# Attention in a two-layer tower: minus the maximum as a 49th row of the stacked queries and keys, in place of a matmul with a selection matrix

## The chip, the cores and the metric

The kernel runs on one core of one Trainium2 chip (trn2). The metric is the device time of one execution in microseconds (us), as the median of several; lower is better. TensorE (PE) multiplies, VectorE (DVE), ScalarE (ACT) and GpSimd (POOL) compute elementwise, SyncE (SP) issues DMAs. Work of the engines is ordered by semaphores: each engine runs its instructions in order, and a wait holds all that is queued behind it.

## What is computed

A tower of two layers over 16 sequences of 256 tokens, 128 features: a token embedding, a recurrent mixing layer with an expert layer, then attention with a second expert layer. The change lies in the attention, which in the reference is:

```python
Q = jnp.einsum('bsd,hde->bhse', x, Wq) + bq[None, :, None, :]
K = jnp.einsum('bsd,hde->bhse', x, Wk) + bk[None, :, None, :]
V = jnp.einsum('bsd,hde->bhse', x, Wv) + bv[None, :, None, :]
scores = jnp.einsum('bhqe,bhke->bhqk', Q, K) * (1.0 / math.sqrt(D_HEAD))
attn = jax.nn.softmax(scores, axis=-1)
out = jnp.einsum('bhqk,bhke->bhqe', attn, V)
concat = out.transpose(0, 2, 1, 3).reshape(B, S, H * d)
return jnp.einsum('bsd,de->bse', concat, Wo) + bo
```

x is the layer norm of h, with 8 heads of 16 features. What comes out is added to h, and a norm, a router (two of eight experts per token) and the experts follow.

## The kernel before

**Layout.** The tokens are 32 tiles of 128, worked in NC = 8 chunks of CH = 4 tiles. A chunk holds two sequences (b = 0, 1); the attention numbers them n = 2i + b, 16 in all. Queries and keys are kept as a high and a low 16-bit part. For every head they are stacked as 48 rows (three products of 16 features: high by high and the two mixed ones), in the buffer `QK`: the heads of even place lie on partitions 0 to 47, those of odd place on 64 to 111 (QB = 64; `par` is 0 or 1), so that one matmul over 48 rows gives a score of nearly 32-bit accuracy. `QK[buf]` has 8 groups of 512 columns, 0 to 3 for the queries of four heads, 4 to 7 for the keys. It is filled by DMA (`stack_rows`) from `stack_dram`, where `HL` (the high and low parts) is written first.

**Two passes of scores.** For the softmax each sequence's scores are made twice. `queries` makes them with the queries on the partitions; VectorE takes the negated maximum of each query over all keys (`maxima` there, TENSOR_REDUCE, line 1401) into `nm`, a tile of 128 queries by two halves q by 128 columns, of which 8 are used. `keys` makes them with the keys on the partitions, as the weighted sum needs them, and there minus the maximum has to be added along the columns. Before, this is a second matmul into the same columns: `maxima(n)` on TensorE transposes `nm` (two 32-bit transposes into bank 7, line 1830), ScalarE copies the result to `nmT` (line 909), and `less_maximum` multiplies it with `sel`, a matrix of zeros and ones that picks one head's row. ScalarE then does exp (`exponentials`, line 916) into `PT`, and `weigh` multiplies by the values, with a column of ones for the sums.

**The order.** It is written out by hand. In `chunk`, for each b and for p = 0 to 3, TensorE does `scores`: keys of sequence n and queries of n + 1 in turn, par 0 then par 1, into banks 0, 1 and 2, 3. Where the next queries lie in the next chunk (b = 1, p = 0) it does `scores_k` and then `scores_q`. Between the steps lie the rest of sequence n - 1 (`turn_sums`, `turn_back`, `output`), the norm, projection and values of later chunks (`norm_chunk`, `project`, `values`), and the router of chunk i - 1 (`route_pe`, `count_pe`). After step 3 come `weigh(0)`, the transposes of the maxima of n + 1, and `weigh(1)`.

VectorE's order per chunk is: maxima of n + 1 at each p; `divide(n - 1)` at p = 0; `places` at b = 0, p = 0 (the counts, on whose end TensorE's `values` waits by s_qp); `residual` at p = 2; the low parts `low` at b = 0, p = 2 and 3; `norm_attended(i - 1)` (statistics) at b = 0, p = 3; `combine` and further statistics at b = 1, p = 1 and 2; `routed_attended(i - 1)` (the choice of experts) at b = 1, p = 3. From the statistics GpSimd makes the norm's constants, ScalarE applies them (`norm_apply`, line 943), and TensorE transposes the result (`norm_pe`, line 1527).

**Semaphores at the change:** a_mx counts maxima (two per p), a_ntr the transposes of the maxima, a_nte the copies of them (TensorE waits for it ahead of step 0), a_sc and a_sk the finished queries and keys, a_ex the exponentials, a_stk the filled stacks. `after(engine, s, k)` waits until s has been counted k times. At the start of the attention VectorE does `combine` and statistics for chunks 0 and 1, the low parts, the maxima of sequence 0, then `combine(2, 2)` and its statistics.

## Time and profile before

| | us |
|---|---|
| median of 3 runs | 921.41 |
| lowest, highest | 920.23, 922.01 |
| the profiled execution | 923.52 |
| its span | 921.7 |

Busy shares of the span, from the first part of the page: TensorE 71%, VectorE 64%, GpSimd 54%, ScalarE 43%; the weight loads, which overlap the matmuls, 53%. The attention lies between about 490 and 738 us of the span, the two expert layers before and behind it. Two parts of the profile matter here. The chain that ended last is followed back from the last instruction, at each step to what released it, so an engine that is busy beside the chain doesn't count in it. The timelines of the engines, laid side by side over one chunk, show which engine waits for which at each point. A busy share says little in this stage, since the engines hand small pieces to each other.

### The profile page before, as it was taken

The page shows a single profiled execution, that of the slowest core. Times are in us where ns is not written, and L with a number is a line of the kernel's source. Part 1 is how long each engine was busy: PE and PEld are TensorE (multiplying, and loading weights), DVE is VectorE, ACT ScalarE, POOL GpSimd, SP SyncE. Part 2 cuts the span into 40 slices and gives each one's busy share as a digit, 9 for nine tenths or more (in the row PEclk, how much of TensorE's full clock was granted, in tenths as well). Part 3 has the DMA queues.
Part 4 walks back from the last instruction along what each step waited for, and adds up shares of the span by engine and source line. Part 5 has one row for each costly group of instructions (what it writes and reads, how often), then busy time and mean ns, then how long its engine had stood idle before and what let it go on. Part 6 is the DMA issues. An engine that isn't in the chain of part 4 may idle for free.

```text
span 921.7 us, 20146 instructions
## 1 busy us (share of the span) xinstructions
PE 653.3 (71%) x5788; PEld 486.0 (53%) x5789; DVE 593.2 (64%) x1648; ACT 397.0 (43%) x828; POOL 497.0 (54%) x712
## 2 busy tenths in 40 slices
PE   2989776776504999999944688877888815998700
PEld 2768453443303888888942345554555414887600
DVE  3468699779752777776742668777666443776516
ACT  1345434223511555555532465666555412555500
POOL 6789590166782676764542213544443462777740
PEclk9989998677556999999986698899787756999955
DMA  6599999311414232212124311122220002333234
GB/s 211 150 334 308 301 291 304 132 38 38 143 43 144 57 100 56 55 54 56 43 64 133 115 47 58 64 65 69 69 63 22 27 32 69 97 96 95 65 104 177
DMA packets 63291, 101.09 MB, mean 110 GB/s; under 512 B 10330, under 2 KB 43870, under 8 KB 62464
## 3 DMA queue, kind: packets, MB, share of 16 engines
q1 hardware_dynamic: 50784, 73.40, 26.1%
q0 software_dynamic: 11696, 26.32, 9.0%
q10 hardware_dynamic: 752, 0.66, 0.4%
q8 instruction: 29, 0.48, 0.2%
q14 instruction: 30, 0.25, 0.1%
HBM read 77.19 MB, written 59.31 MB: 148 GB/s over the span
## 4 chain that ended last, share of the span: by engine, by line
PE 51%; DVE 17%; issue 14%; POOL 10%; ACT 3%; DMA 3%; SPq 1%; DVEq 1%; ACTq 0%; POOLq 0%
PE PS L1487 38%; PE PS L1716 8%; POOL region L468 3%; POOL ybuf L656 2%; PE PS L1527 2%; POOL xbuf L619 2%; PE PS L1685 2%; DVE early L1401 2%; DVE work L1160 2%; DVE h L1310 2%; DMA ybuf<-work 1%; DVE work L1150 1%; DVE work L1153 1%; DVE work L1157 1%; ACT xn L835 1%
## 5 line engine op out<-in xcount | busy, mean ns | idle before, releaser
L656 POOL DMA_INDIRECT ybuf<-work x160 | 172.5, 1078 | 113.8 <-ACT work L882 70.3
L619 POOL DMA_INDIRECT xbuf<-xrow,pos x128 | 136.7, 1068 | 143.0 <-DVE pos L1221 91.5
L1487 PE MATMUL PS<-work,region 128*128 128x256 bf16 (+1 forms) x1472 | 162.3, 340 | 0.0
L869 ACT ACTIVATE work<-PS 128x512 f32<-128x512 f32 x120 | 71.6, 597 | 158.3 <-PE PS L1487 158.3
L1285 DVE TENSOR_TENSOR work<-work,PS 128x512 f32<-128x512 f32 x120 | 82.5, 687 | 70.6 <-PE PS L1487 61.1
L1487 PEld LDWEIGHTS PS<-work,region 128*128 (+1 forms) x1472 | 107.7, 108 | 30.1 <-issue 11.5
L1401 DVE TENSOR_REDUCE early<-PS 128x2 f32<-128x512 f32 x128 | 83.1, 685 | 49.3 <-PE PS L1487 48.2
L1716 PE MATMUL PS<-region,work 128*128 x1440 | 101.0, 221 | 5.5 <-ACT work L882 4.6
L1716 PEld LDWEIGHTS PS<-region,work 128*128 128x128 bf16 x1440 | 88.4, 98 | 12.8 <-issue 8.9
L1290 DVE TENSOR_TENSOR work<-work 128x512 bf16<-128x512 f32 x120 | 87.5, 729 | 1.8 <-ACT work L873 1.7
L1487 PE MATMUL PS<-early 128*128 128x256 f32 x280 | 77.4, 411 | 7.9 <-DVE early L1071 4.5
L916 ACT ACTIVATE work<-PS 128x512 f32<-128x512 f32 x128 | 69.4, 593 | 24.6 <-PE PS L1487 24.2
L1685 PE MATMUL PS<-idb,early 128*128 128x128 bf16 x320 | 32.2, 225 | 66.8 <-issue 33.2
L1527 PE MATMUL PS<-sh_sb,xn 128*128 128x128 f32 x128 | 26.2, 341 | 71.4 <-ACT xn L943 27.3
L873 ACT ACTIVATE work<-work 128x512 bf16<-128x512 f32 x120 | 74.7, 623 | 0.3 <-DVE work L1285 0.3
L1487 PE MATMUL PS<-region 48*128 48x256 f16 x512 | 65.8, 305 | 10.6 <-DVE early L1401 5.4
L1487 PEld LDWEIGHTS PS<-early 128*128 128x128 f32 x280 | 53.0, 204 | 22.3 <-DVE early L1071 5.3
L1271 DVE COPY work<-PS 128x512 bf16<-128x512 bf16 x80 | 33.6, 420 | 45.6 <-PE PS L1685 45.6
L1487 PE MATMUL PS<-work,xT 128*128 128x256 bf16 x480 | 61.0, 279 | 0.0
L1310 DVE SCALAR_TENSOR_TENSOR h<-region,wts,h 128x128 f32<-128x128 f32 (+1 forms) x128 | 37.1, 352 | 35.6 <-SPq L428 32.5
L1527 PEld LDWEIGHTS PS<-sh_sb,xn 128*128 128x128 f32 x128 | 18.0, 172 | 77.5 <-ACT xn L943 27.6
L1685 PEld LDWEIGHTS PS<-idb,early 128*128 128x128 bf16 x320 | 21.2, 100 | 70.6 <-issue 68.8
(324 smaller groups left out, 1212.6 us busy)
## 6 DMA issues: line engine op xcount, KB each, us to landing
xbuf<-blank SPq DMA_DIRECT2D x2, 16640.0 KB, 95.0
early<-xbuf SPq DMA_DIRECT2D x80, 130.0 KB
region<-ybuf SPq DMA_DIRECT2D x32, 256.0 KB, 4.8
region<-stack_dram SPq DMA_DIRECT2D x90, 64.0 KB, 2.2
region<-w SPq DMA_DIRECT2D x2, 2048.0 KB, 13.9
stack_dram<-HL SPq DMA_DIRECT2D x15, 256.0 KB, 2.1
region<-w POOLq DMA_DIRECT2D x3, 1024.0 KB, 5.6
ybuf<-work POOLq DMA_INDIRECT x160
```

The costliest lines, as they stand in the source:

```text
L619: pool.indirect_dma_start(flat, bass.IndirectOffsetOnAxis(ap=pos[:, t, k:k + 1], axis=0), xra[:, t, 2 * k:2 * k + SENT], None).then_inc(s_ ...
L656: pool.indirect_dma_start(ybuf, bass.IndirectOffsetOnAxis(ap=dest[:, n, a:a + 1], axis=0), ysb[:, n % 4, a, :], None, bounds_check=2 * CAP ...
L869: act.activation(sg[:, j % 2, :], bank[2 * (j % 2)], ACT.Silu).then_inc(f_sg, 1)
L873: act.activation(hh[:, (j - 1) % 4, :, :].rearrange("p c n -> p (c n)"), h32[:, (j - 1) % 2, :], ACT.Copy).then_inc(f_hh, 1)
L916: act.activation(PT[:, p % 2, s:s + 2, :].rearrange("p s n -> p (s n)"), bank[par], ACT.Exp, scale=DH ** -0.5).then_inc(a_ex, 1)
L1285: dve.tensor_tensor(h32[:, j % 2, :], sg[:, j % 2, :], bank[2 * (j % 2) + 1], ALU.mult).then_inc(f_hm, 1)
L1290: dve.tensor_tensor(hl[:, (j - 1) % 4, :, :].rearrange("p c n -> p (c n)"), h32[:, (j - 1) % 2, :], hh[:, (j - 1) % 4, :, :].rearrange("p ...
L1401: dve.tensor_reduce(heads, PS[:, first + par, :].rearrange("p (c n) -> p c n", c=2), AX, ALU.max, negate=True).then_inc(a_mx, 1)
L1487: return pe.matmul(o, lhsT, rhs, start=first, stop=last)
L1527: last = pe.transpose(dest[:, j * P:(j + 1) * P], xn[:, j, :], IDN)
L1685: last = pe.transpose(o[:, at:at + P], xs[:, j // per, t, 2 + a * P:2 + (a + 1) * P], idb[:, :])
L1716: last = pe.matmul(bank[6 + m][:, tw], x[:, j % 4, c, tw], w, start=(q == c == t == 0 and w is w_hi and x is hh), stop=(q == per - 1 and c ...
```

## The change

Minus the maximum becomes one more row of the stacks. Row 0 of each half (partitions 0 and 64) holds, on the keys' side, ones; on the queries' side zeros while `queries` reads them, and minus the maximum while `keys` does. The stacks move down by one partition, and each matmul contracts 49 rows. `less_maximum`, `sel` and `nmT` go: 256 matmuls. For this

- `nm` gets four columns blocks of 128 per half q, in 16 bits; a head's value lies in column 0 or 64 of a block, and TensorE transposes 8 blocks of 16 bits per sequence with a 16-bit identity `idh` (copied once at the start) in place of two of 32 bits, so that partition 0 holds the 1024 values of the even heads and partition 64 those of the odd ones;
- ScalarE copies partition 0 into row 0 of the queries, and VectorE partition 64 (`second_row`): a new wait on a_ntr and a new instruction in VectorE's order, behind the maxima of p = 3, in b = 0 behind `norm_attended`, in b = 1 ahead of `routed_attended`; for sequence 0 ahead of `combine(2, 2)`;
- TensorE waits for both copies ahead of step 0;
- VectorE writes ones to the keys' rows once (four memsets of 1 x 2048), ahead of the first low parts, and each first half of a stack brings two DMAs of zeros for the queries' rows, ahead of the others in SP's queue (a_rd now counts 14 DMAs per chunk instead of 12).

```diff
+            if w == 0:
+                for par in range(2):
+                    eng.dma_start(QK[buf][QB * par:QB * par + 1, 0:4, :], zeros[par].unsqueeze(0)).then_inc(a_rd, 16)
...
+        def maximum_row(n, par):
+
+            return QK[n // 2 % 2][QB * par:QB * par + 1, 0:4, (n % 2) * T:(n % 2 + 1) * T]
+
+        def turned_maxima(par):
+
+            return bank[7][QB * par:QB * par + 1, :].bitcast(F16).rearrange("p (g n) -> p g n", g=4)
...
-                act.activation(nmT[:, :], bank[7][:, 0:256], ACT.Copy).then_inc(a_nte, 1)
+                act.activation(maximum_row(n, 0), turned_maxima(0), ACT.Copy).then_inc(a_nte, 1)
...
+            def second_row(n):
+
+                after(dve, a_ntr, n + 1)
+                dve.tensor_copy(maximum_row(n, 1), turned_maxima(1)).then_inc(a_nte, 1)
...
+                        if p == 3 and not (b and last):
+                            second_row(n + 1)
                         if b == 1 and p == 3 and not first:
                             routed_attended(i - 1)
...
+            after(dve, f_y, units_of(0)[1])
+            for buf in range(2):
+                for par in range(2):
+                    dve.memset(QK[buf][QB * par:QB * par + 1, 4:8, :], 1.0)
...
-                    after(pe, a_nte, n + 1)
+                    after(pe, a_nte, 2 * n + 2)
                 for par in range(2):
                     after(pe, a_ex, 8 * n + 2 * p + par - 1)
                     after(pe, a_mx, 8 * n + 8 + 2 * p + par - 1)
                     keys(n, buf, b, p, par, 0)
                     queries(n + 1, buf_q, 1 - b, p, 1 - par, 0, 2)
-                    less_maximum(p, par, 0)
+                    keys(n, buf, b, p, par, 1).then_inc(a_sk, 1)
                     queries(n + 1, buf_q, 1 - b, p, 1 - par, 1, 2).then_inc(a_sc, 1)
-                    keys(n, buf, b, p, par, 1)
-                    less_maximum(p, par, 1).then_inc(a_sk, 1)
...
+                o = bank[7].bitcast(F16)
                 for q in range(2):
-                    last = pe.transpose(bank[7][:, q * P:(q + 1) * P], nm[:, q, :], IDN)
+                    for g in range(4):
+                        at = (2 * g + q) * P
+                        last = pe.transpose(o[:, at:at + P], nm[:, q, g, :], idh[:, :])
```

VectorE at the end of a chunk's second half (b = 1, p = 3) and the begin of the next, before; the maxima (L1401) are followed by the routing of the previous chunk (L1194 to L1204) and the next maxima, `divide` (L1407, L1409) and `places`:

```order
L1401 TENSOR_REDUCE early<-PS 128x2 x2
L1194 TENSOR_TENSOR xrow<-xn,xrow 128x4x128
L1174 COPY lg<-PS 128x32
L1178 MAX mx<-lg 128x8 x4
L1183 MAX_INDEX ix<-mx,lg 128x8 x4
L1187 COPY topv<-mx 128x8
L1188 CAST topc<-ix 128x8
L1200 TENSOR_TENSOR early<-cn,topc 128x64
L1204 TENSOR_TENSOR mk<-early 128x32
L1401 TENSOR_REDUCE early<-PS 128x2 x2
L1407 RECIPROCAL work<-PS 128x16
```

And now (`region` is where QK lies):

```order
L1410 TENSOR_REDUCE nm<-PS 128x2 x2
L1416 COPY region<-PS 1x4x256
L1203 TENSOR_TENSOR xrow<-xn,xrow 128x4x128
L1183 COPY lg<-PS 128x32
L1187 MAX mx<-lg 128x8 x4
L1192 MAX_INDEX ix<-mx,lg 128x8 x4
L1196 COPY topv<-mx 128x8
L1197 CAST topc<-ix 128x8
L1209 TENSOR_TENSOR early<-cn,topc 128x64
L1213 TENSOR_TENSOR mk<-early 128x32
L1410 TENSOR_REDUCE nm<-PS 128x2 x2
L1421 RECIPROCAL work<-PS 128x16
```

The copy stands between the maxima and the routing. TensorE at the end of a first half, before, from the last projection over `weigh(0)`, the transposes (L1830) and `weigh(1)` to step 0 of the second half:

```order
L1487 MATMUL PS<-xnF,wqk_sb 128x512
L1487 MATMUL PS<-work,region 32x256 x8
L1830 MATMUL PS<-sh_sb,early 128x128 x2
L1487 MATMUL PS<-work,region 32x256 x8
L1487 MATMUL PS<-region 128x256
L1487 MATMUL PS<-early,sel 128x256
```

And now:

```order
L1508 MATMUL PS<-xnF,wqk_sb 128x512
L1508 MATMUL PS<-work,region 32x256 x8
L1845 MATMUL PS<-idh,nm 128x128 x8
L1508 MATMUL PS<-work,region 32x256 x8
L1508 MATMUL PS<-region 128x256 x8
L1868 MATMUL PS<-sh_sb,work 128x128 x4
```

The transposes are 8 instead of 2 at the same place, and step 0 has 8 matmuls in one piece, where the matmuls with `sel` stood between those of `region` (four of them in each step).

## Rows read from the trace of the kernel before

The chip and its engines are named as in the profile: PE, DVE, ACT, POOL. Times are us from the start of the span.

**Rows 1.** The page, part 4: the chain that ended last, by engine.
```profile
PE 51%; DVE 17%; issue 14%; POOL 10%; ACT 3%; DMA 3%; SPq 1%; DVEq 1%; ACTq 0%; POOLq 0%
```

**Rows 2.** Windows: us, busy us and count per engine, PEclk, DMA share, GB/s.
```profile
646.00:654.00 8.00, 8.00 (x57) 5.08 (x55) 5.64 (x21) 3.65 (x8) 6.37 (x11) 0.50 0.17 48
724.00:733.00 9.00, 9.00 (x71) 5.50 (x70) 2.90 (x19) 3.92 (x9) 2.56 (x3) 0.50 0.08 26
```

**Rows 3.** Timeline, TensorE: step 0 and the norm, second half of chunk 4.
```profile
639.90 0.29 PE L1487 MATMUL PS<-region 48*128 48x256 f16 x2
...
645.35 1.09 PE L1527 MATMUL PS<-sh_sb,xn 128*128 128x128 f32 x4 [2.09 <-issue]
```

**Rows 4.** Timeline, TensorE: start, us, engine, line, operation, tiles, form.
```profile
625.51 0.28 PE L1487 MATMUL PS<-region 48*128 48x256 f16 x2
...
626.32 0.66 PE L1853 MATMUL PS<-sh_sb,work 128*128 128x128 f32 x4
...
646.37 0.39 PE L1487 MATMUL PS<-region 48*128 48x256 f16 x2
...
647.76 1.22 PE L1487 MATMUL PS<-early,work 128*128 128x128 f32 x4
```

**Rows 5.** The chain in order of time, chunk 3 to 4: start, us, what.
```profile
622.81 1.26 DVE early L1401 x2
...
626.87 1.28 DVE early L1401 x2
...
629.21 1.89 PE PS L1487 x20
...
633.34 5.24 PE PS L1487 x48
```

**Rows 6.** Timeline, TensorE, first expert layer: four transposes, what follows.
```profile
331.43 0.39 PE L1685 MATMUL PS<-idb,early 128*128 128x128 bf16 x4
331.65 1.47 PE L1487 MATMUL PS<-work,region 128*128 128x256 bf16 x12
```

**Rows 7.** Timeline, TensorE: transposes of the maxima, and `values`; [idle before].
```profile
624.12 0.44 PE L1830 MATMUL PS<-sh_sb,early 128*128 128x128 f32 x2 [0.40 <-DVE early L1401]
...
629.21 1.13 PE L1487 MATMUL PS<-early,xnF 128*128 128x128 f32 x8 [1.70 <-DVE cnt L1213]
...
653.70 0.69 PE L1830 MATMUL PS<-sh_sb,early 128*128 128x128 f32 x2
```

**Rows 8.** Groups of VectorE by form, the whole run: busy, mean ns.
```profile
L1271 DVE COPY work<-PS 128x512 bf16<-128x512 bf16 x80 | 33.6, 420 | 45.6 <-PE PS L1685 45.6
...
L1386 DVE MEMSET region<- 128x512 f32 x2 | 1.0, 485 | 0.1
...
L1246 DVE TENSOR_TENSOR early<-early,fac 1x320 f32<-1x320 f32 x2 | 1.0, 478 | 0.1
```

**Rows 9.** The page, part 5: ScalarE's exponentials.
```profile
L916 ACT ACTIVATE work<-PS 128x512 f32<-128x512 f32 x128 | 69.4, 593 | 24.6 <-PE PS L1487 24.2
```

**Rows 10.** Timeline, VectorE, chunks 4, 5 and 7; [idle before <-releaser].
```profile
639.01 0.86 DVE L1082 BATCH_NORM_STATS2 st<-h 128x6 f32<-128x128 f32 x4
640.02 0.38 DVE L1087 BATCH_NORM_AGGREGATE mv<-st 128x2 f32<-128x6 f32 x4
640.85 1.29 DVE L1401 TENSOR_REDUCE early<-PS 128x2 f32<-128x512 f32 x2 [0.45 <-PE PS L1487]
...
656.23 1.29 DVE L1401 TENSOR_REDUCE early<-PS 128x2 f32<-128x512 f32 x2 [0.74 <-PE PS L1487]
...
710.08 1.29 DVE L1401 TENSOR_REDUCE early<-PS 128x2 f32<-128x512 f32 x2 [1.39 <-PE PS L1487]
```

**Rows 11.** Timelines, start of the attention: VectorE, GpSimd, TensorE.
```profile
495.88 0.75 DVE L1391 SCALAR_TENSOR_TENSOR HL<-PS,bqk_sb,HL 128x512 f16<-128x512 f32 x1 [6.65 <-ACT HL L903]
...
513.29 2.30 DVE L1310 SCALAR_TENSOR_TENSOR h<-region,wts,h 128x128 f32<-128x128 f32 x8
...
517.25 0.23 POOL L680 TENSOR_SCALAR rq<-mv 128x4 f32<-128x4 f32 x1 [24.86 <-DVE mv L1087]
...
522.09 1.09 PE L1527 MATMUL PS<-sh_sb,xn 128*128 128x128 f32 x4 [2.95 <-issue]
```

More of the change, by code:

```diff
@@ L62, in build @@
 def build(nc, tok, table, vraw, dft, vecs, mixT, projw, scales, shifts, routers, w0, w1, wqk, bqk, wvo, rows, consts,
-          blank, out):
+          blank, zeros, out):
     with ExitStack() as ctx:
@@ L212, in build @@
         rows_sb = sb("rows_sb", [P, 2, P])
-        sel = sb("sel", [P, H, P], F16)
+        nm = sb("nm", [P, 2, 4, P], F16)
+        idh = sb("idh", [P, P], F16)
         QK = [region[:, 2, at:at + 2048].bitcast(F16).rearrange("p (g n) -> p g n", g=8) for at in (0, 2048)]
@@ L223, in build @@
         rz = part(5632, 2 * H, None)
-        nm = later(2 * P, F32, "p (q n) -> p q n", q=2)
-        nmT = later(P, F16)
         s_tok, s_in = sem("s_tok"), sem("s_in")
@@ L333, in stack_rows @@
                 for par in range(2):
-                    at = QB * par + c * DH
+                    at = QB * par + 1 + c * DH
                     eng.dma_start(QK[buf][at:at + DH, 4 * w:4 * w + 4, :], rows_[par]).then_inc(a_rd, 16)
+        def maximum_row(n, par):
+            return QK[n // 2 % 2][QB * par:QB * par + 1, 0:4, (n % 2) * T:(n % 2 + 1) * T]
+        def turned_maxima(par):
+            return bank[7][QB * par:QB * par + 1, :].bitcast(F16).rearrange("p (g n) -> p g n", g=4)
         def apart(eng):
@@ L356, in _ @@
             sp.dma_start(proj_sb[:, :, :], projw).then_inc(s_w, 16)
-            sp.dma_start(cn[:, :], consts[:, 0:CN]).then_inc(s_c2, 16)
-            sp.dma_start(sel[:, :, :], consts[:, CN:].bitcast(F16).rearrange("p (s n) -> p s n", s=H)
-                         ).then_inc(s_c2, 16)
+            sp.dma_start(cn[:, :], consts).then_inc(s_c2, 16)
             sp.dma_start(Wr[:, :, :], routers).then_inc(s_wr, 16)
@@ L411, in stack @@
                     stack_rows(sp, w, i % 2)
-                sp.wait_ge(a_rd, 192 * (i + 1))
+                sp.wait_ge(a_rd, 224 * (i + 1))
                 sp.sem_inc(a_stk, 1)
@@ L661, in _ @@
                 if c == 0:
-                    pool.wait_ge(s_c2, 32)
+                    pool.wait_ge(s_c2, 16)
                     pool.tensor_copy(xid[:, :, 0], ids[:, 0, :])
@@ L1010, in _ @@
             dve.tensor_copy(idb[:, :], IDN)
+            dve.tensor_copy(idh[:, :], IDN)
             dve.wait_ge(s_vr, 16)
@@ L1333, in split_dve @@
                                          ALU.subtract)
-            dve.wait_ge(s_c2, 32)
+            dve.wait_ge(s_c2, 16)
             dve.memset(one[:, :], 1.0)
@@ L1378, in _ @@
                     places(m - 1, m - 1)
-            dve.memset(nm[:, :, :], 0.0)
+            dve.memset(nm[:, :, :, :], 0.0)
             tables(0)
@@ L1399, in maxima @@
                     after(dve, a_sc, 8 * n + 2 * p + o + 1)
-                    heads = nm[:, p // 2, QB * par + 2 * (p % 2):QB * par + 2 * (p % 2) + 2]
+                    heads = nm[:, p // 2, 2 * (p % 2):2 * (p % 2) + 2, QB * par:QB * par + 1].rearrange("p c a -> p (c a)")
                     dve.tensor_reduce(heads, PS[:, first + par, :].rearrange("p (c n) -> p c n", c=2),
                                       AX, ALU.max, negate=True).then_inc(a_mx, 1)
+            def second_row(n):
+                after(dve, a_ntr, n + 1)
+                dve.tensor_copy(maximum_row(n, 1), turned_maxima(1)).then_inc(a_nte, 1)
             def divide(n):
@@ L1467, in _ @@
                     low(1, p)
+            second_row(0)
             combine(2, 2)
@@ L1588, in _ @@
             norm_pe(NC - 1)
-            pe.wait_ge(s_c2, 32)
+            pe.wait_ge(s_c2, 16)
             pe.wait_ge(s_wr, 16)
@@ L1772, in stack @@
             def stack(buf, which, g, par, b, at, w):
-                return QK[buf][QB * par:QB * par + 3 * DH, 4 * which + g, b * T + at:b * T + at + w]
+                return QK[buf][QB * par:QB * par + 3 * DH + 1, 4 * which + g, b * T + at:b * T + at + w]
             def queries(n, buf, b, p, par, c, first):
@@ L1784, in keys @@
                 return mm(PS[:, par, c * T:(c + 1) * T], stack(buf, 1, g, par, b, (p % 2) * P, P),
-                          stack(buf, 0, g, par, b, 0, T), True, False)
-            def less_maximum(p, par, c):
-                s = 4 * (p // 2) + 2 * par + c
-                r = slice(QB * par, QB * par + 3 * DH)
-                return mm(PS[:, par, c * T:(c + 1) * T], sel[r, s, :], nmT[r, :], False, True)
+                          stack(buf, 0, g, par, b, 0, T), True, True)
             def scores_q(n, buf, b, p, first=2, behind=0):
@@ L1807, in scores_k @@
                     for c in range(2):
-                        keys(n, buf, b, p, par, c)
-                        last = less_maximum(p, par, c)
+                        last = keys(n, buf, b, p, par, c)
                     last.then_inc(a_sk, 1)
@@ L1814, in scores @@
                 if p == 0:
-                    after(pe, a_nte, n + 1)
+                    after(pe, a_nte, 2 * n + 2)
                 for par in range(2):
@@ L1946, in constants @@
     tri = np.triu(ones, 1)
-    sel = np.zeros((P, H, P), np.float16)
-    for s in range(H):
-        sel[QB * (s // 2 % 2) + 2 * (s // 4) + s % 2, s] = 1
     token = np.arange(NT)[None, None, :] + NT * np.arange(P)[:, None, None]
     ids = (token + CAP * np.arange(2)[None, :, None]).reshape(P, -1).astype(np.int32).view(np.float32)
-    consts = np.concatenate([np.broadcast_to(head, (P, head.size)), tri, ids,
-                             sel.reshape(P, -1).view(np.float32)], 1)
+    consts = np.concatenate([np.broadcast_to(head, (P, head.size)), tri, ids], 1)
     blank = np.zeros((P, 8, ROW // 2), np.int32)
     blank[:, :, 0] = blank[:, :, P + 1] = NOWHERE
-    return {"consts": consts, "blank": blank.reshape(P, -1).view(np.float32), "shifts": shifts, "dft": dft,
+    return {"consts": consts, "zeros": np.zeros((2, 4, CW), np.float16), "blank": blank.reshape(P, -1).view(np.float32), "shifts": shifts, "dft": dft,
             "scales": np.ascontiguousarray(np.broadcast_to(sc, (P, 4, STEPS_B)))}
```

## Prediction

> **What bounds the kernel now.** I read the chain that ended last first: 51% of it is TensorE, 17% VectorE, 14% gaps between engines [rows 1]. In the attention (490 to 738 us) the chain changes its engine every few microseconds. It is a ring: TensorE makes scores, VectorE takes their maxima, TensorE transposes these, ScalarE brings them back, and the next batch entry's keys wait. So I followed the ring through one chunk, engine by engine. A step (p = 0 to 3) has for each of two halves `par` two matmuls of `keys` (for the exponentials), two of `queries` (for the next entry's maxima) and, before, two of `less_maximum`: 12 in all. A turn is the passage from step 3 of one batch entry to step 0 of the next.
>
> TensorE's clock has two levels here. After the pause of 2.09 us ahead of the norm's transposes in the second half of every chunk it falls: 646 to 654 us run at a granted 0.50, 724 to 733 too [rows 2, 3]. A step takes 626.32 - 625.51 = 0.81 us at 2.4 GHz and 647.76 - 646.37 = 1.39 us at 1.2 GHz [rows 4]. With 8 of 12 matmuls left I take 0.54 and 0.93: 0.27 and 0.46 saved. Over 64 steps that would be 17 to 29 us of TensorE time, if all of it were on the path. It isn't: what ends last is shown by the rest.
>
> **Turn with a router behind it, clock at 2.4 GHz (chunk 3).** VectorE's last maxima end at 622.81 + 1.26 = 624.07, the routing of the previous chunk (`routed_attended`) follows at once, and the next maxima start right behind it, at 626.87: 2.8 us of routing, no gap. From there the chain goes on through the division and the counts to the values at 629.21 [rows 5]. VectorE is the bound of this turn. The change puts `second_row` between the maxima and the routing, and it waits (a_ntr) for TensorE's transposes. Queued behind it on VectorE: the routing, the next maxima, the counts, on which TensorE's `values` waits. Its price has three parts.
> Eight transposes of 16 bits in place of two of 32. Four took 331.65 - 331.43 = 0.22 us of issue and 0.39 to the last end [rows 6]; so eight take 0.22 + 0.39 = 0.6 us at 2.4 GHz, about 1.0 at 1.2. Two before: 0.44 and 0.69 [rows 7].
> VectorE's copy of 1 x 1024 16-bit elements out of PSUM. Nearest row: 128 x 512 in 0.42 us [rows 8]. Not below 0.42, not above 0.84; a fixed part isn't doubled, so 0.7. Another one-partition operation (1 x 320 elements) takes 0.48 [rows 8], so one partition earns no discount.
> Together 0.6 + 0.04 for the signal + 0.7 = 1.35, with the start of the transposes 0.05 after the maxima 1.4 us, all on the path.
>
> The Trainium skill (Trainium Kernel Development and Optimization, Best Practices) says to tile always to 128 partitions; a rule against this change, and the 1 x 320 row bears it out. Would an operation cost by its volume instead, the copy would be next to free and the turn would cost 0.7 instead of 1.4.
>
> ScalarE's half of the rows goes beside `weigh`: 512 elements take 0.593 us [rows 9], 1024 at most 1.19, I take 1.0. Step 0 then starts at about 625.8 instead of 625.51, which is hidden, as the maxima that follow it start at 628.3 only.
>
> Gains in the same chunk: step 1 is hidden behind ScalarE's norm, step 2 of the first half is partly held by the exponentials (0.2 counts), step 2 of the second half at 1.2 GHz gives 0.46. Net of this kind of chunk: 1.4 - 0.2 - 0.46 = +0.75.
>
> **The same turn with the clock at 1.2 GHz (chunk 4 read; in four of the five turns between chunks 1 and 6 TensorE's `weigh` stands ahead of these maxima in the chain).** Here TensorE is late: the transposes start at 653.70, behind `weigh`, and VectorE waits 0.74 us before its maxima at 656.23 [rows 7, 10]. Steps 2 and 3 each save 0.46, so the transposes start at 652.78; + 1.0 = 653.8; + 0.04 + 0.7 = 654.5; + 2.8 of routing = 657.35 instead of 656.23: +1.15, less the 0.2 of the first half: about +1.0. So the saved matmuls bring the end forward by 0.9 and the new wait on VectorE takes 1.9 back. Four of these and one of the first: 4 x 1.0 + 0.75 = **+4.75**.
>
> **Turn from the first to the second half of a chunk.** VectorE does the norm's statistics (639.01), which end at 640.40, then waits 0.45 for TensorE [rows 10]. `second_row` comes behind them: 640.4 to 641.1, step 0 at 641.15 instead of 639.90 [rows 3]. What is late next: maxima 0 by 0.9 us. This is covered: the chain goes through GpSimd's norm constants to TensorE's transposes at 645.35, before which TensorE stands still for 2.09 us [rows 3], and the statistics are ahead of the new wait in VectorE's order. Cost **0**; without cover 1.25 x 7 = 8.8 us.
>
> **Last turn and last chunk.** Before chunk 7 VectorE had 1.39 us of idle time instead of 0.74 [rows 10], so the turn costs 1.2 - 0.65 = +0.55. In the last half there are no more maxima and TensorE alone is the chain at 1.2 GHz [rows 2]; two steps of 8 matmuls become 4: -0.9. Together **-0.4**. In chunk 0 steps 2 and 3 run at half clock on the path, -0.9, and step 2 of chunk 1, -0.2: **-1.1**.
>
> **Start of the attention.** The maxima of entry 0 are followed on VectorE by `combine(2, 2)` at 513.29 and statistics, on which GpSimd (517.25), ScalarE and, after 2.95 us of waiting, TensorE (522.09) depend [rows 11]. `second_row(0)` comes ahead of it: 0.15 + 1.0 for transposes at half clock + 0.7 = **+1.9**, all on the path. Four new memsets of 1 x 2048 16-bit elements lie in VectorE's 6.65 us of idle time before 495.88 [rows 11]. The row for 512 elements is 0.485 us [rows 8]: by four times that a memset costs 1.9, four 7.8, 1.1 beyond the idle time; at twice the pace for 16 bits 3.9, hidden. And two more DMAs in front of SP's six for the first stack. I take **+0.6** for both, from 0 to 1.5.
>
> The Trainium skill (VectorE: DVE Perf Modes, Zero memsets can be issued as uint32) states one cycle per element whatever the type: this is the upper end, and with it the sum would be 0.5 higher. No row here has a 16-bit memset.
>
> **At no cost:** the copy of the 16-bit identity at the start and the dropped load of `sel`, since GpSimd's gathers of the table end last there; the larger memset of `nm` ahead of the first expert layer, since GpSimd's scatter ends last there; and the zero DMAs of later chunks, which go out on SyncE a whole half chunk before TensorE waits for a_stk. With that cover gone each would cost well under 1 us. A contraction of 49 rows instead of 48 streams the same 256 columns.
>
> **Sum:** 4.75 + 0 - 0.4 - 1.1 + 1.9 + 0.6 = +5.75 us. The profiled execution took 923.52 (span 921.7), 2.1 above the median of 921.41; with the change it would take 929.3, and the median 927.2.
>
> **Rivals.**
> A, the forecast: 924 to 931 with the copy between 0.42 and 0.84 and the start between 0 and 1.5. Chance 0.50.
> B, the clock falls once more, in the first half of a chunk. TensorE now stands still for 1.70 us ahead of `values` [rows 7]; with the turn 1.4 longer it is some 3 us, with only the counts in between. 1.70 us was not followed by a fall there, 2.09 was in every chunk [rows 2, 3]. At half clock the work takes 1.39 / 0.81 = 1.7 times as long; of the 1.89 + 5.24 us of TensorE on the chain behind it [rows 5] about half would be hit: 0.7 x 3.6 = 2.5 us in five chunks, 12.5 in all: 940, in fewer chunks 932 to 940. Chance 0.22. The Trainium skill (TensorE: Matmul & The Clock Gate, HAM oscillation) warns of idle gaps that throw the clock back; the pauses of these rows agree.
> C, faster. Step 0 of the second half starts 1.25 later, so the pause of 2.09 shrinks to about 1.2, less than the 1.70 that cost nothing. If the clock stays up, the two steps, `weigh` and the router between 645.35 and 654 run at 2.4 GHz and VectorE sets the turn: routing starts about 1.7 us earlier than in A, five times, and the last half saves 4: 927.2 - 8.5 - 4 = 915. It decides from a pause below 1.7 us. Against it: the time shifts into a second pause ahead of step 0, so TensorE is no busier overall. Chance 0.16.
> D, no change: the turn's new wait is shorter than I think (transposes and copy under 0.8 us) and the gains of steps fill it: 920 to 923. Chance 0.12.
>
> **Numbers.** Predicted is A. With 0.2 left out the range reaches from 917, inside C, to 940, B. Slower by over 0.2% (a measurement of this kernel can't tell less from no change): A and B, 0.71 (a little of A ends within); within 0.2%: 0.12; faster: 0.17.
>
> **What would show it.** Right: VectorE's copy near 0.7 us between the last maxima and the routing, with some 0.65 us of idle time that TensorE's transposes end; steps of 8 matmuls at 0.54 us; chunks 0.75 to 1.0 us longer; no time lost outside the attention. Wrong: chunks shorter than before with a granted clock near 1 in the second half (C), or a clock of 0.5 behind `values` (B), or maxima that start after the routing without delay (D).

## The result, and the profile after

The changed kernel takes 947.73 us (median of 4 executions, 944.28 to 949.36) against 921.71 us for the kernel before on the same chip: a ratio of 1.0278, 95% interval 1.0245 to 1.0311. That is 26 us slower. The direction was forecast, with 927.2 us, but not the size: 947.7 lies outside the range of 917 to 940. The profiled execution took 944.28 us, at the lower end of the four; its span is 941.5 us, 19.8 us above that of before.

From the page of the changed kernel, part 1 and part 2 (forty slices of the span; PEclk is the granted clock in tenths), and part 4 (the chain by engine):

```profile
span 941.5 us, 19862 instructions
...
PE 662.8 (70%) x5628; PEld 482.9 (51%) x5629; DVE 611.0 (65%) x1669; ACT 406.9 (43%) x828; POOL 494.4 (53%) x712
...
PEclk9999997776558999999955777776777766999955
...
PE 46%; DVE 22%; issue 14%; POOL 10%; ACT 3%; DMA 3%; SPq 1%; DVEq 1%; ACTq 0%; POOLq 0%
```

VectorE's share of the chain rose from 17% to 22%, and TensorE's fell from 51% to 46% [rows 1]. In the attention (slices 21 to 31) no slice is above seven tenths of the clock. I measure the attention by the starts of the norm's transposes in the first half (they stand once in each chunk; the piece of 5.24 us in [rows 5] begins where one of them ends). Five such starts run from 548.57 to 662.08 us before, which is 28.4 us per chunk. After, they are:

```profile
549.21 0.63 PE L1548 MATMUL PS<-sh_sb,xn 128*128 128x128 f32 x4 [1.45 <-issue]
...
680.02 1.09 PE L1548 MATMUL PS<-sh_sb,xn 128*128 128x128 f32 x4 [0.79 <-issue]
```

(680.02 - 549.21) / 4 = 32.7 us: each chunk is 4.3 us longer. Here is one turn in VectorE's timeline, chunk 3 to 4 (start, us, engine, line, operation; in brackets the idle time before and what ended it):

```profile
600.75 1.30 DVE L1410 TENSOR_REDUCE nm<-PS 128x2 f16<-128x512 f32 x2 [0.43 <-PE PS L1508]
603.92 0.69 DVE L1416 COPY region<-PS 1x1024 f16<-1x1024 f16 x1 [1.88 <-PE PS L1845]
604.64 0.69 DVE L1203 TENSOR_TENSOR xrow<-xn,xrow 128x512 bf16<-128x512 f32 x1
...
607.66 1.29 DVE L1410 TENSOR_REDUCE nm<-PS 128x2 f16<-128x512 f32 x2
```

and on TensorE, from the keys and queries of step 3 over `weigh(0)`, the transposes, `weigh(1)` and step 0 to the counts, `values`, and the two norms behind it:

```profile
600.00 1.04 PE L1508 MATMUL PS<-region 49*128 49x256 f16 x8
600.96 1.96 PE L1508 MATMUL PS<-work,region 128*32 128x256 f32 x16
602.85 1.03 PE L1845 MATMUL PS<-idh,nm 128*128 128x128 f16 x8
603.82 1.84 PE L1508 MATMUL PS<-work,region 128*32 128x256 f32 x16
605.59 0.61 PE L1508 MATMUL PS<-region 49*128 49x256 f16 x8
...
607.80 0.51 PE L1508 MATMUL PS<-mk,trb 128*128 128x8 bf16 x14 [0.71 <-DVE mk L1213]
610.00 2.05 PE L1508 MATMUL PS<-early,xnF 128*128 128x128 f32 x8 [1.70 <-DVE cnt L1222]
...
614.42 1.09 PE L1548 MATMUL PS<-sh_sb,xn 128*128 128x128 f32 x4 [0.79 <-issue]
...
628.89 0.70 PE L1548 MATMUL PS<-sh_sb,xn 128*128 128x128 f32 x4 [1.04 <-issue]
```

Two things are new. VectorE has nothing to do for 1.88 us, since TensorE, at half clock, first finishes `weigh(0)` and only then makes the transposes; before, it went straight from these maxima to the routing [rows 5]. And TensorE, which before went from step 0 to the counts with no pause, now waits 0.71 us for them and 1.70 us more for `values`, which then takes 2.05 us instead of the 1.13 of [rows 7]. The turn shown is one of five. Ahead of the counts the five pauses are 0.61 to 1.49 us. Ahead of `values` all are 1.70, where before they were 1.70 in the turn of [rows 7] and 1.03 to 1.06 in the other four; `values` takes 1.33 to 2.05 us instead of 1.13. The windows say the same (us, busy us and count per engine, granted clock):

```profile
609.00:614.00 5.00, 3.63 (x18) 2.51 (x18) 2.58 (x9) 1.80 (x5) 2.06 (x2) 0.50 0.08 24
614.00:620.00 6.00, 5.58 (x27) 3.08 (x28) 1.74 (x4) 3.84 (x9) 1.92 (x2) 0.58 0.10 33
...
625.00:629.00 4.00, 2.26 (x22) 1.09 (x18) 3.52 (x9) 2.94 (x7) 2.72 (x9) 1.00 0.02 6
629.00:636.00 7.00, 7.00 (x49) 4.41 (x48) 5.81 (x20) 4.08 (x9) 5.96 (x9) 0.52 0.14 45
```

The clock is down to 1.2 GHz twice in a chunk: behind `values` in the first half, and, as before, behind the norm in the second [rows 2].

The new instructions themselves, from the groups by form (busy, mean ns of one, idle before):

```profile
L1416 DVE COPY region<-PS 1x1024 f16<-1x1024 f16 x16 | 11.0, 689 | 13.6 <-PE PS L1845 13.4
...
L1481 DVE MEMSET region<- 1x2048 f16 x4 | 7.1, 1765 | 1.7 <-issue 1.7
```

```profile
L917 ACT ACTIVATE region<-PS 1x1024 f16<-1x1024 f16 x16 | 16.2, 1012 | 31.2 <-PE PS L1845 31.2
```

### The profile page after: what moved, and what is told of

The parts are those of the page before. It is cut to its first block, busy times and chain, and to the rows that moved or that the text cites. A ratio compares the mean times of both kernels' runs of the same rounds, so it can differ in the third digit from the quotient of the medians.

```text
span 941.5 us, 19862 instructions
## 1 busy us (share of the span) xinstructions
PE 662.8 (70%) x5628; PEld 482.9 (51%) x5629; DVE 611.0 (65%) x1669; ACT 406.9 (43%) x828; POOL 494.4 (53%) x712
## 4 chain that ended last, share of the span: by engine, by line
PE 46%; DVE 22%; issue 14%; POOL 10%; ACT 3%; DMA 3%; SPq 1%; DVEq 1%; ACTq 0%; POOLq 0%
PE PS L1508 32%; PE PS L1737 7%; DVE nm L1410 3%; POOL region L476 3%; POOL ybuf L664 2%; POOL xbuf L627 2%; PE PS L1548 2%; DVE h L1319 2%; PE PS L1706 2%; DVE work L1169 2%; DVE st L1091 1%; DVE work L1159 1%; DVE work L1162 1%; PE PS L1845 1%; DVE work L1166 1%
## 5 line engine op out<-in xcount | busy, mean ns | idle before, releaser
L1508 PE MATMUL PS<-work,region 128*128 128x256 bf16 (+1 forms) x1472 | 165.2, 349 | 0.0
L1410 DVE TENSOR_REDUCE nm<-PS 128x2 f16<-128x512 f32 x128 | 82.5, 690 | 48.4 <-PE PS L1508 48.2
L1548 PE MATMUL PS<-sh_sb,xn 128*128 128x128 f32 x128 | 28.5, 364 | 61.6 <-ACT xn L951 27.2
L1508 PE MATMUL PS<-region 49*128 49x256 f16 x512 | 58.3, 339 | 18.2 <-DVE nm L1410 8.7
L688 POOL TENSOR_SCALAR rq<-mv 128x4 f32<-128x4 f32 x16 | 3.9, 247 | 105.6 <-DVE mv L1096 105.1
```

Source lines behind the costliest of these rows:

```text
L1410: dve.tensor_reduce(heads, PS[:, first + par, :].rearrange("p (c n) -> p c n", c=2), AX, ALU.max, negate=True).then_inc(a_mx, 1)
L1508: return pe.matmul(o, lhsT, rhs, start=first, stop=last)
```

## The experiments

Theory 1: the wait on VectorE ahead of the routing is the cause, directly and because it lengthens TensorE's pauses ahead of `values`, so that the clock falls there too. Theory 2, the rival: the 256 matmuls that are gone make TensorE less busy, and that costs the clock. Each kernel ran beside the kernel before on the same chip (920.93, 920.13 and 921.81 us in the three groups of runs). A difference between kernels of two groups is given by the medians; by the ratios it comes out up to 3 us otherwise. The last two columns are read over the stretch from the second to the sixth norm of the first halves: its length per chunk, as above, and TensorE's granted clock in it (1.00 is 2.4 GHz).

| kernel | us | ratio to before, 95% | per chunk | clock |
|---|---|---|---|---|
| before | 921.71 | | 28.4 | 0.88 |
| after | 947.73 | 1.0278 (1.0245 to 1.0311) | 32.7 | 0.73 |
| fewer_only | 922.15 | 1.0035 (0.9994 to 1.0075) | 29.4 | 0.81 |
| wait_only | 944.65 | 1.0246 (1.0205 to 1.0287) | 31.8 | 0.84 |
| after_full_steps | 949.0 | 1.029 (1.0244 to 1.0336) | 32.7 | 0.77 |
| after_fill_values | 936.72 | 1.0166 (1.0125 to 1.0207) | 30.8 | 0.83 |
| act_both | 935.03 | 1.0156 (1.0121 to 1.0191) | 30.8 | 0.78 |
| row_behind | 934.66 | 1.0155 (1.012 to 1.0189) | 30.4 | 0.79 |
| ones_late | 946.46 | 1.0261 (1.0235 to 1.0288) | 32.8 | 0.73 |
| before_fill_norm | 912.9 | 0.9928 (0.99 to 0.9956) | 27.7 | 0.92 |
| before_fill_both | 904.87 | 0.9802 (0.9774 to 0.983) | 27.0 | 0.98 |
| fewer_fill_both | 908.8 | 0.9857 (0.9826 to 0.9888) | 26.8 | 0.97 |
| after_fill_both | 927.36 | 1.0078 (1.005 to 1.0106) | 29.8 | 0.93 |
| behind_fill_both | 927.27 | 1.0042 (1.0002 to 1.0081) | 30.2 | 0.93 |

### The removal alone, and the wait alone

fewer_only, against the kernel before: the matmuls with `sel` go, and nothing replaces them; the exponentials subtract a constant, so each query's own maximum isn't subtracted, though it is still taken, turned and copied.

```diff
-                        keys(n, buf, b, p, par, c)
-                        last = less_maximum(p, par, c)
+                        last = keys(n, buf, b, p, par, c)
...
+                                   bias=shift[:, 0:1], scale=DH ** -0.5).then_inc(a_ex, 1)
```

> The kernel before without the 256 less_maximum matmuls and nothing else on VectorE: exp takes the score minus a constant 40 (scaled), the maxima are still taken, turned and copied, but not used. Theory 1 (the new wait on VectorE lengthens TensorE's pause ahead of values, and that makes the clock fall): without the wait the clock stays as before; 916 to 923 us. Theory 2 (fewer matmuls alone leave TensorE less busy, and that lowers the clock): 932 to 945 us, mean granted clock near 0.80.

922.15 us: no difference that can be measured (of ten executions three took 929 to 933 us). TensorE does a third less in each step, and the time becomes a longer pause ahead of the norm in the second half, 2.33 us here against 2.09 [rows 3]:

```profile
614.13 0.82 PE L1529 MATMUL PS<-sh_sb,xn 128*128 128x128 f32 x4 [2.33 <-issue]
```

The spacing of the chunks is even 1.0 us longer than before. In two of the four chunks the clock also falls behind the first half's norm (a mean of 0.88 from 572.3 to 586.4 us and from 630.5 to 644.7), where it is 1.00 in the other two, and over the stretch it is 0.81 instead of 0.88. So fewer matmuls do lower the clock somewhat; the expectation had it stay as before. What that costs is about what is won outside the stretch: from the end of the first statistics (489.23 us before, 485.40 here) to its start it takes 1.3 us less, and from its end to the end of the span 1.7 less. So the matmuls that the change saves are worth nothing in this order of work.

wait_only, against the kernel before: VectorE waits for the transposes of the maxima and does one 1 x 512 operation of 0.68 us to a scratch row, where the change has its copy; TensorE waits for it too. All 12 matmuls of a step stay.

```diff
+            def second_row(n):
+
+                after(dve, a_ntr, n + 1)
+                src = sh_sb[QB:QB + 1, :, :].rearrange("p a n -> p (a n)")
+                dve.tensor_tensor(scratch[QB:QB + 1, :], src, src, ALU.add).then_inc(a_nte, 1)
...
-                    after(pe, a_nte, n + 1)
+                    after(pe, a_nte, 2 * n + 2)
```

> The kernel before with all 12 matmuls per step, plus VectorE's wait for the transposes and a dummy operation of 0.68 us (1 x 512 elements) in the place of second_row. Theory 1: the pause ahead of values grows to 3 us, the clock falls there; 936 to 948 us. Theory 2: only the wait's own 1.1 us per turn, 924 to 931 us, clock as before.

944.65 us: by the ratios 2.46 of the 2.78%, some 23 of the 26 us, with no matmul removed, no row added and no memset. The trace has the same wait on VectorE:

```profile
605.90 0.68 DVE L1409 TENSOR_TENSOR scratch<-sh_sb 1x512 f32<-1x512 f32 x1 [1.82 <-PE PS L1840]
```

The expectation held in its time and only in part in its mechanism: behind the same 1.70 us of pause `values` kept its clock in one chunk and lost it in the next:

```profile
611.86 1.13 PE L1497 MATMUL PS<-early,xnF 128*128 128x128 f32 x8 [1.70 <-DVE cnt L1214]
...
640.97 1.95 PE L1497 MATMUL PS<-early,xnF 128*128 128x128 f32 x8 [1.70 <-DVE cnt L1214]
```

It kept it in three of five chunks, and in one of these the clock fell right behind (the norm at 581.54 us took 1.09 us). The chunk from 645.29 to 676.93 us has no fall in its first half: the granted clock is 1.00 from 645 to 658 us, 0.51 from 658 to 668, where it was down before too, and 0.98 from 668 to 677. It still takes 31.6 us, 3.2 more than before. So here the wait costs that much without a second fall of the clock.

after_full_steps, against the changed kernel: zero matrices are multiplied in the places of the removed matmuls.

```diff
+            def nothing(par, c):
+
+                r = slice(QB * par, QB * par + 3 * DH)
+                return mm(PS[:, par, c * T:(c + 1) * T], idh[r, :], zer[r, :], False, True)
```

> The changed kernel with a matmul of zeros added in each place of less_maximum, so that a step has 12 matmuls again. Theory 1: no gain, 948 to 956 us. Theory 2: the clock is back, 926 to 934 us.

949.0 us, and 32.7 us per chunk, both as in the changed kernel. The clock in the stretch rises from 0.73 to 0.77, so the missing matmuls do count a little in it, but putting them back gives no time back. With fewer_only this rules out theory 2 as the cause of the 26 us.

### The clock, and the place of the wait

after_fill_values, against the changed kernel: matmuls whose result nobody reads (128 x 256, into a bank that is free there) fill the pauses around the counts.

```diff
+            def fill(k):
+
+                for _ in range(k):
+                    mm(bank[4][:, 0:2 * P], idb[:, :], trb[:, :, :].rearrange("p a n -> p (a n)"), True, True)
...
                         if b == 0 and p == 0 and i > 1:
+                            fill(5)
                             count_pe(i + NC - 2)
+                            fill(11)
```

> The changed kernel with matmuls that nothing uses in TensorE's two pauses ahead of values (5 ahead of the counts, 11 behind them, 256 columns each, into bank 4). If the clock's fall ahead of values is what the forecast lacked, the first half of each chunk runs at 2.4 GHz again and the time is 926 to 934 us. If the loss is in the waits themselves, 946 to 952 us.

936.72 us, 11.0 less than the changed kernel. `values` is back at 1.13 us in all five chunks that have the fill:

```profile
607.16 1.36 PE L1508 MATMUL PS<-trb,idb 128*128 128x256 bf16 x11
609.00 1.13 PE L1508 MATMUL PS<-early,xnF 128*128 128x128 f32 x8 [0.48 <-DVE cnt L1222]
```

So the second fall of the clock costs the changed kernel 11 of the 26 us (10 by the ratios). I expected 926 to 934: what remains, 15 us, is more than the forecast's sum. VectorE's timeline in this kernel shows why:

```profile
630.33 1.29 DVE L1410 TENSOR_REDUCE nm<-PS 128x2 f16<-128x512 f32 x2 [0.42 <-PE PS L1508]
633.50 0.69 DVE L1416 COPY region<-PS 1x1024 f16<-1x1024 f16 x1 [1.88 <-PE PS L1845]
...
637.47 1.29 DVE L1410 TENSOR_REDUCE nm<-PS 128x2 f16<-128x512 f32 x2
```

The norm of the second half begins at 624.93 here, so 12.5 us pass to the maxima at 637.47. Before, it was 656.23 - 645.35 = 10.9 us in chunk 4 [rows 3, 10], but 9.7, 9.7 and 9.3 us in the three chunks ahead of it (561.18 to 570.85, 589.35 to 599.05, 617.55 to 626.87). I come back to this.

row_behind, against the changed kernel: only the order on VectorE.

```diff
-                        if p == 3 and not (b and last):
-                            second_row(n + 1)
                         if b == 1 and p == 3 and not first:
                             routed_attended(i - 1)
+                        if p == 3 and not (b and last):
+                            second_row(n + 1)
```

> The changed kernel with VectorE's copy behind the routing (b = 1) instead of ahead of it. Theory 1a (the routing's delay counts): gains 8 to 15 us, 932 to 940. Theory 1b (either way the next maxima come 1.3 us later, now because step 0 waits for the copy, and TensorE's pause only moves ahead of step 0): 943 to 952 us.

934.66 us: 13 us come back with two pairs of lines exchanged. The copy no longer waits, and the routing follows the maxima at once:

```profile
601.74 1.26 DVE L1410 TENSOR_REDUCE nm<-PS 128x2 f16<-128x512 f32 x2
602.92 0.68 DVE L1203 TENSOR_TENSOR xrow<-xn,xrow 128x512 bf16<-128x512 f32 x1
...
605.92 0.69 DVE L1416 COPY region<-PS 1x1024 f16<-1x1024 f16 x1
607.20 1.29 DVE L1410 TENSOR_REDUCE nm<-PS 128x2 f16<-128x512 f32 x2 [0.59 <-PE PS L1508]
```

Its price moved: TensorE's step 0 waits 0.77 us for the copy, and the maxima of step 0 wait 0.59 us for that step, so some 1.4 us (0.69 + 0.59, with the signals) remain on the path. Part of the 13 us is the clock: the pause ahead of `values` is 1.19 to 1.36 us here, and `values` keeps its 1.13 us in three of five chunks.

act_both, against the changed kernel: ScalarE copies both rows one after the other, and VectorE's order is that of before.

```diff
+                act.activation(maximum_row(n, 1), turned_maxima(1), ACT.Copy).then_inc(a_nte, 1)
...
-                        if p == 3 and not (b and last):
-                            second_row(n + 1)
...
-            second_row(0)
```

> The changed kernel with both copies on ScalarE (2 x 1.01 us in a row), so VectorE's order is that of before. If VectorE's wait ahead of the routing and its effect on the clock make the loss, most of it goes: step 0 starts 1 us later than with two engines, the next maxima some 0.4 us behind the routing, 928 to 936 us. If the loss is in the extra time between the transposes and step 0, whoever copies, 945 to 955 us.

935.03 us, the same as row_behind. VectorE's wait is gone, but TensorE's step 0 now waits for the second copy, which makes the pause ahead of it in every turn:

```profile
606.49 0.61 PE L1506 MATMUL PS<-region 49*128 49x256 f16 x8 [1.12 <-ACT region L918]
...
609.38 1.13 PE L1506 MATMUL PS<-early,xnF 128*128 128x128 f32 x8 [1.28 <-DVE cnt L1223]
```

With no filling matmul `values` keeps its 1.13 us in all five chunks here, so the fall at `values` goes when the routing isn't held. But the clock now falls behind the first half's norm in each chunk (a mean of 0.79 to 0.83 up to the next norm, where it is 0.99 to 1.00 before), and neither place makes the copies free.

ones_late, against the changed kernel: the four memsets go behind the first low parts.

```diff
             after(dve, f_y, units_of(0)[1])
+            for w in range(2):
+                low(0, w)
             for buf in range(2):
                 for par in range(2):
-                    dve.memset(QK[buf][QB * par:QB * par + 1, 4:8, :], 1.0)
-            for w in range(2):
-                low(0, w)
+                    dve.memset(QK[buf][QB * par:QB * par + 1, 4:8, :], 1.0).then_inc(s_IS, 1)
...
             after(pe, a_stk, 1)
+            pe.wait_ge(s_IS, 5)
```

> The changed kernel with the four memsets of ones behind the low parts of chunk 0 instead of ahead of them; TensorE waits for them ahead of its first scores. In the changed kernel the low parts start at 495.64 us although VectorE's work ahead of the memsets ended 2.4 us earlier than before (norm start 479.19 against 481.62), so the memsets are worth about 1.8 to 2.2 us if all of them are on the path. Then: 945 to 947 us against 947.7. If the memsets were covered by the DMAs of the stacks, or TensorE now waits for the memsets instead (four of 1.77 us plus gaps, some 8 us behind the low parts): 947 to 953 us, no gain or a loss. I expect the first, with a chance of 0.55: the stacks take several us to come back by DMA.

946.46 us; the intervals overlap, so the run doesn't tell it from the changed kernel. The trace does: the low parts again begin 6.73 us behind the statistics (6.65 in [rows 11]; 8.8 in the changed kernel), but TensorE's first scores wait 4.53 us for the memsets.

```profile
496.49 0.75 DVE L1400 SCALAR_TENSOR_TENSOR HL<-PS,bqk_sb,HL 128x512 f16<-128x512 f32 x1 [6.73 <-ACT HL L911]
```

```profile
507.88 0.76 PE L1508 MATMUL PS<-region 49*128 49x256 f16 x8 [4.53 <-DVE region L1483]
```

From the end of the statistics to the first scores it is 17.5 us before (489.23 to 506.76), 19.1 after (486.81 to 505.94) and 18.1 here (489.75 to 507.88). By these the memsets, with the two DMAs of zeros, cost 1.6 us where the change has them and 0.6 behind the low parts; but the stretch varies from 16.8 (wait_only) to 17.7 us (before_fill_both) in kernels without them, so the 0.6 isn't told from nothing.

### With the clock held

If 256 matmuls are worth nothing because the clock falls anyway, they may be worth something when it doesn't. And both kernels lose the clock in the second half. Five kernels are to hold it there with filling matmuls ahead of the norm's transposes; four of them fill at `values` too.

before_fill_norm, against the kernel before:

```diff
-            def norm_chunk(k, projected):
+            def norm_chunk(k, projected, filled=0):
...
                 after(pe, a_lo, projected)
+                fill(filled)
...
-                            norm_chunk(norm_R(i - 1), 2 * i + 5 if more else 2 * NC)
+                            norm_chunk(norm_R(i - 1), 2 * i + 5 if more else 2 * NC, 16)
```

> The kernel before with 16 matmuls that nothing uses (256 columns each) in TensorE's pause of 2.09 us ahead of the norm's transposes in the second half of each chunk. If this pause makes the clock fall there, the second halves run at 2.4 GHz: 905 to 915 us. If the clock falls whatever is done in the pause: 920 to 926 us.

912.9 us, 0.7% faster than the kernel before. The norm's transposes in the second half keep their 0.66 us, but now the clock falls at `values` in four of five chunks, behind the same 1.70 us that [rows 7] showed without a fall:

```profile
584.36 0.66 PE L1527 MATMUL PS<-sh_sb,xn 128*128 128x128 f32 x4 [0.32 <-ACT xn L943]
594.74 2.04 PE L1487 MATMUL PS<-early,xnF 128*128 128x128 f32 x8 [1.70 <-DVE cnt L1213]
```

before_fill_both adds 8 filling matmuls between the counts and `values`:

```diff
                             count_pe(i + NC - 2)
+                            fill(8)
```

> The kernel before with 16 filling matmuls (128 x 256, into a free bank, result unused) ahead of the norm's transposes in the second half and 8 ahead of values in the first half. With the 16 alone the kernel took 912.9 us, but the granted clock was seen to fall at values (a values matmul group of 2.05 us behind a pause of 1.70 us). If the clock is what counts there as well: 906 to 912 us, and values near 1.1 us in every chunk. If the filling matmuls delay values by more than the clock gives: 913 to 917.

904.87 us, 2.0% faster than the kernel before, the fastest of all and a little below what I expected. Behind the first chunks both places now run at 2.4 GHz:

```profile
595.99 1.03 PE L1487 MATMUL PS<-trb,idb 128*128 128x256 bf16 x8
597.83 1.13 PE L1487 MATMUL PS<-early,xnF 128*128 128x128 f32 x8 [0.81 <-DVE cnt L1213]
...
613.33 1.91 PE L1487 MATMUL PS<-trb,idb 128*128 128x256 bf16 x16
615.51 0.66 PE L1527 MATMUL PS<-sh_sb,xn 128*128 128x128 f32 x4 [0.28 <-ACT xn L943]
```

fewer_fill_both is the same without the matmuls with `sel` (fewer_only's edit and before_fill_both's fills).

> The same filling matmuls as in before_fill_both, in the kernel without its 256 matmuls with the selection matrix (a constant stands in place of the maximum in the exponential; the maxima are still taken, turned and copied). It leaves out the subtraction of each query's own maximum. It shows what the 256 matmuls are worth when the clock is held. If they are on the path at full clock, 0.27 us per step in some 20 steps: 3 to 8 us less than before_fill_both. If they are hidden behind VectorE and ScalarE (theory of the ring: VectorE's routing and ScalarE's exponentials set the pace at full clock): within 3 us of before_fill_both. I expect the second, chance 0.7.

908.8 us, 3.9 more than 904.87 and so just outside my "within 3 us", on the side away from a gain; the spacing is 26.8 us against 27.0. With the clock held the 256 matmuls are still hidden.

after_fill_both is the changed kernel with the fills of after_fill_values and 9 filling matmuls ahead of the norm.

> The changed kernel with the filling matmuls ahead of values (5 and 11) and 9 more in the pause ahead of the norm's transposes of the second half. With the clock up nearly everywhere the loss that is left is that of the waits alone: 922 to 932 us.

927.36 us, as expected. Against before_fill_both that is 22.5 us more, 2.8 us per chunk. The clock isn't held as well here, 0.93 against 0.98: in four of five chunks the 9 filling matmuls take 2.12 to 2.13 us instead of 1.15, so it had fallen ahead of them. But a difference of 0.05 in the clock compares with 0.15 between the kernels without filling, and the change still costs nearly what it cost there.

behind_fill_both has these fills and row_behind's order.

> The changed kernel with the second row's copy behind the routing instead of ahead of it (934.7 us alone) and with the filling matmuls of the changed kernel with both fills (927.4 us alone): 16 around the counts, 9 ahead of the norm. If the two causes, the wait ahead of the routing and the clock, add up, the best of the change: 916 to 924 us. If the filling already took away what the order costs: 925 to 929 us. Neither theory puts it below 912.9, the kernel before with filling at the norm alone.

927.27 us, the second expectation and no gain over after_fill_both. The two remedies don't add up: once the clock is held, TensorE's `weigh(0)` is no longer late, VectorE's wait in the turn is 0.72 us instead of 1.88 (the copies of after_fill_both), and putting the copy behind the routing trades it for the wait of step 0, which is 1.95 to 2.02 us in these turns.

## Why the prediction was wrong

**What held.** The sizes of the new instructions: VectorE's copy 0.69 us (0.7), ScalarE's 1.01 (1.0), eight transposes 0.62 and 1.03 (0.6 and 1.0), a step of 8 matmuls 0.96 us from its start to what follows at half clock (600.00 to 600.96; 0.93 forecast). The mechanism: VectorE's new wait holds the routing, and with it the next maxima, the counts and `values`; wait_only shows it alone. The transition from the first to the second half cost nothing where the clock stayed up in between: in after_fill_values the norms are 624.93 - 612.50 = 12.43 us apart in four of five chunks, 12.64 before (632.71 to 645.35). The removed matmuls as a gain of almost nothing on the path: fewer_only. From the last of the five norms to the end of the span it is 259.6 us before and 261.5 after, so nothing large was lost behind the attention.

**The step that failed first: the turn at half clock, read in chunk 4 and taken four times.** The forecast wrote +1.15, less 0.2: +1.0 per chunk. after_fill_values, which has the turn without the second fall, gives 30.8 - 28.4 = +2.4. The turn itself was sized nearly right, from the norm to the next maxima 657.35 - 645.35 = 12.0 us against 12.5 measured; what it was compared with was wrong. Chunk 4 was the slowest of its kind before: 10.9 us from the norm to the maxima, with 0.74 us of VectorE's idle time in it [rows 10], where three others took 9.3 to 9.7. In two of these the clock had come back before the transposes of the maxima (0.44 us at 597.15 and at 624.12 us, the latter in [rows 7]), and in all of them the routing ran beside `weigh`. A wait for the transposes undoes just that overlap. The wait and copy are 1.88 + 0.69 = 2.57 us, against 0.65 + 0.7 in the forecast's full-clock turn; that turn was priced with transposes that begin 0.05 us behind the maxima, while TensorE, still at half clock, had 1.96 us of `weigh(0)` ahead of them. Mis-sized: five times 1.4 us, some 7 us.

**The second: the rival B as a rival.** It happened. It was priced well, 12.5 us in five chunks; after_fill_values gives 11.0. It got a chance of 0.22 because "1.70 us was not followed by a fall there, 2.09 was in every chunk". Neither half bears that weight. The row of 1.70 us is one case: in the other four chunks the pause ahead of `values` was 1.03 to 1.06 us. And the second halves of the kernel before have shorter pauses than 2.09, each followed by half clock (granted 0.50 from 676 to 680 and from 699.8 to 706 us):

```profile
674.72 0.63 PE L1527 MATMUL PS<-sh_sb,xn 128*128 128x128 f32 x4 [1.74 <-issue]
...
676.60 1.22 PE L1487 MATMUL PS<-early,work 128*128 128x128 f32 x4
...
699.00 0.63 PE L1527 MATMUL PS<-sh_sb,xn 128*128 128x128 f32 x4 [1.45 <-issue]
...
700.96 1.22 PE L1487 MATMUL PS<-early,work 128*128 128x128 f32 x4
```

So the trace gave no boundary between 1.70 and 2.09, and rival C, which wanted a pause below 1.7, was no better founded. In the changed kernel the two pauses together are 2.3 to 3.2 us, where the forecast said some 3, and the clock fell in all five. In before_fill_norm the bare 1.70 us was followed by a fall in four of five chunks. The range should have carried B on top of a dearer turn: its upper end was B on A's own sizes.

**The third: the start of the attention.** +1.9 + 0.6 forecast. The first scores came 1.6 us later behind the statistics by the four memsets (1.77 us each, with 0.46 between them), and from the first scores to the norm it took 17.5 us instead of 15.3: 2.2. Together 3.8, so 1.3 more; the first of the two is known to some 0.5 us only (see ones_late). The memset went by its elements, 1765 / 2048 = 0.86 ns each; halving it for 16 bits was wrong. By the Trainium skill (VectorE: DVE Perf Modes, Zero memsets can be issued as uint32), one cycle per element whatever the type, the upper end would have been taken; the trace agrees, with 0.86 ns for each 16-bit element and 485 / 512 = 0.95 for each 32-bit one [rows 8].

**The sum.** 927.2, + 11.0 for the second fall, + 7 for the turn, + 1.3 for the start: 946.5, against 947.7 measured. The 11.0 and the 7 both come from after_fill_values, so that the sum closes says only that nothing large was lost elsewhere.

**The other rivals.** C, the clock staying up in the second half, did not come: the pause ahead of the norm did shrink, from 2.09 to 1.04 us, but others of 1.03, 0.37 and 0.20 us lay ahead of steps 0 and 1 (624.72, 626.29 and 626.88 us), and the clock fell all the same (window 629 to 636 us). That the time shifts into a second pause was named as its weak point. C was priced at 12 us below A; filling ahead of the norm gave the changed kernel 9.4 us (936.7 to 927.4) and the kernel before 0.7%, neither with the clock fully held. D fell with the first wait of 1.88 us. The rule to tile to 128 partitions (the Trainium skill, Trainium Kernel Development and Optimization, Best Practices) is borne out by this case: 1 x 1024 elements took 0.69 us on VectorE, where 128 x 512 take 0.42 [rows 8].

## What to carry to other kernels

Before an engine gets a new wait, look at what it does today while the awaited work is still running: that overlap is the price, and it must be read in several repetitions of the loop, since the one that already has slack shows the smallest. An operation removed from the engine with the most busy time is worth nothing unless the chain waits for it; a run with only the removal tells so at once. And where short pauses cost TensorE its clock, a few matmuls nobody reads can be worth more than many that are saved: here 24 per chunk took 2.0% off, while leaving 256 out gave nothing.

## What the runs showed that I had not expected

- The fall of the clock isn't decided by the one pause in front of it. 1.70 us ahead of `values` was not followed by half clock in the one chunk of the kernel before that has it, was followed by it within `values` in two of five with wait_only, and in four of five with before_fill_norm, although there TensorE had been kept busier. Four pauses of 0.2 to 1.04 us in a row did it too (the changed kernel at 629 us). What a fill changes in one place can move the fall to the next.
- The clock's cost and the wait's cost overlap: filling alone gave the changed kernel 20 us (947.7 to 927.4), the exchange of two pairs of lines 13, both together 20. Behind the first half's norm is a third place where the clock can fall. It explains the gaps between a chunk's two norms: in row_behind they are 12.4 us in the two chunks where the clock stays up (a mean of 0.99 to 1.00), 13.8 and 13.9 at a mean of 0.88, and 14.9 at 0.73. What sets the fall in a given chunk I have not settled.
